# A Mamba block with conditional layer norm: later batches' norm on GpSimd and ScalarE, and a new order of gates, dt products and output products

## The diff under test

For batches 1 to 3, VectorE keeps only `bn_stats` (from batch 2 on one row tile at a time, two scans apart) and `bn_aggr`; GpSimd adds the epsilon, negates the mean, takes the power and makes the shift, and ScalarE normalises the rows. The gates of all passes but the last come 1.5 positions later. The dt products of chunks 2 and 3 of batch 0 are put behind the first dBu products. TensorE gets filler transposes in the first prologue. In the last batch, the output products of the first three chunks are put among the last 14 scans, in `work_ps`, with the last two `yt` in `y_ps`; the last product by C is split in two.

```diff
             put(-99, "dve", "stats", 0, 0)
+            put(-98.9, "dve", "mean", 0, 0)
...
+            put(-87.05, "pe", "warm", 4)
+            put(-86.9, "pe", "warm", 9)
+            put(-84.2, "pe", "warm", 2)
...
-                put_stage((-84.9, -84.5, -83.95, -83.9)[c], "dt", c, 0)
-                put((-84.9, -68.5, -67.5, -66.5)[c], "act", "dt", c, 0)
+                put_stage((-84.9, -84.5, -2.85, -2.8)[c], "dt", c, 0)
+                put((-84.9, -68.5, -66.5, -65.5)[c], "act", "dt", c, 0)
...
-            ln = -85.5 if first else front - 6
-            put(ln, "dve", "stats", 0, b)
-            put(ln + (0.5 if first else 2), "pool", "rstd", 0, b)
-            put(0.5 if first else ln + 4, "dve", "xh", 0, b)
+            if first:
+                put(-86.6, "dve", "stats", 0, b)
+                put(-86.55, "dve", "mean", 0, b)
+                put(-85, "pool", "rstd", 0, b)
+                put(-64, "act", "xh", 0, b)
+            else:
+                for k in range(KT):
+                    put(front - 15 + 2 * k + 0.5, "dve", "stats", k, b)
+                put(front - 7.5, "dve", "mean", 0, b)
+                put(front - 7, "pool", "rstd", 0, b)
+                put(front - 2.5, "act", "xh", 0, b)
...
-                done = max((q + 1) * PASS + SUM_LAG + 1.4, silu_at(b) + 3)
+                done = max((q + 1) * PASS + SUM_LAG + (2.9 if q < BATCHES * C - 1 else 1.4), silu_at(b) + 3)
                 put(done, "dve", "gate", b, c)
-                put_shared(done + 1.1, "yt", c, b, 1.2)
+                if b < last or c < C - 2:
+                    put_shared(done + 1.1, "yt", c, b, 1.2)
+                else:
+                    put_stage(done + 1.1, "yt", c, b)
+                    put(done + 2.3, "act", "yt", c, b)
...
-                put(UNITS + (SUM_LAG + 1 if c < C - 1 else SUM_LAG + 5) + 0.1 * c + 0.01 * i, "pe", "o", i, last, c)
+                put(UNITS + (-14, -11.4, -6.4, SUM_LAG + 5)[c] + (1.4 if c < C - 1 else 0.1) * i, "pe", "o", i, last, c)
...
             if kind == "o" and b == last:
-                bank_of[kind, j, b] = spare[j]
+                bank_of[kind, j, b] = work_ps[j][:]
+                previous[kind, j, b] = holder[j]
+            elif kind == "yt" and (kind, j, b) not in bank_no:
+
+                bank_of[kind, j, b] = y_ps[j % 2][:]
                 previous[kind, j, b] = None
...
                 elif what[0] == "rstd":
                     b = what[2]
-                    pool.wait_ge(ln_step, 3 * b + 3)
+                    if b > 0:
+                        pool.wait_ge(mean_ready, b + 1)
+                        pool.wait_ge(xh_ready, b)
+                        nc.gpsimd.tensor_scalar(var_eps[:], mean_var[:, :, 1], EPS, None, ALU.add).then_inc(eps_added, 1)
+                        nc.gpsimd.tensor_scalar(minus_mean[:], mean_var[:, :, 0], -1.0, None, ALU.mult).then_inc(minus_ready, 1)
+                    pool.wait_ge(eps_added, b + 1)
                     nc.gpsimd.tensor_tensor(rstd[:], var_eps[:], minus_half[:], ALU.pow).then_inc(rstd_ready, 1)
+                    if b > 0:
+                        pool.wait_ge(rstd_ready, b + 1)
+                        pool.wait_ge(minus_ready, b)
+                        nc.gpsimd.tensor_tensor(shift_rows[:], minus_mean[:], rstd[:], ALU.mult).then_inc(shift_ready, 1)
...
-                        if b == last:
-                            pe.wait_ge(scan_done, UNITS)
...
+                elif what[0] == "warm":
+
+                    for _ in range(what[1]):
+                        nc.tensor.transpose(spare[0][:, 0:P], ident[:], ident[:])
...
-                    else:
-                        pe.wait_ge(prod_last, 1)
                     for n in range(2):
+                        if g == G - 1:
+                            pe.wait_ge(prod_last, n + 1)
...
+                if kind == "xh":
+                    act.wait_ge(shift_ready, b)
+                    for k in range(KT):
+                        op = nc.scalar.activation(x_sb[:, k, :], x_sb[:, k, :], ACT.Identity, scale=rstd[:, k:k + 1],
+                                                  bias=shift_rows[:, k:k + 1])
+                    op.then_inc(xh_ready, 1)
+                    return
...
-                    nc.vector.tensor_tensor(prod[:, g % RP].rearrange("p n t -> p (n t)"),
-                                            h[:, g % RH].rearrange("p n t -> p (n t)"), c_rep[:, j, :],
-                                            ALU.mult).then_inc(prod_last, 1)
+                    for n in range(2):
+                        nc.vector.tensor_tensor(prod[:, g % RP, n, :], h[:, g % RH, n, :], c_rep[:, j, n * T:(n + 1) * T],
+                                                ALU.mult).then_inc(prod_last, 1)
```

More of the change, by code:

```diff
@@ L88, in mamba_block @@
         rstd = sb("rstd", [P, KT])
+        minus_mean = sb("minus_mean", [P, KT])
+        shift_rows = sb("shift_rows", [P, KT])
         dtu = sb("dtu", [P, 2, T])
@@ L145, in mamba_block @@
         WIDTH = {"xt": DC, "in": C, "z": KT, "xp": 1, "dt": C, "bct": 1, "du": C, "yt": C, "o": DC}
-        ln_step = sem("ln_step")
+        stats_ready = sem("stats_ready")
+        mean_ready = sem("mean_ready")
+        eps_added = sem("eps_added")
+        minus_ready = sem("minus_ready")
+        shift_ready = sem("shift_ready")
         rstd_ready = sem("rstd_ready")
@@ L303, in group_no @@
             return (b * C + c) * J + j
+        last = BATCHES - 1
         for b in range(BATCHES):
@@ L327, in mamba_block @@
                 put(-1 if b == 0 else (b * C - 1) * PASS + 2 * j + 5, "sp", "load_c", j, b)
-        last = BATCHES - 1
         for c in range(C):
             for i in range(DC):
-                put(UNITS + (SUM_LAG + 1 if c < C - 1 else SUM_LAG + 5) + 0.1 * c + 0.01 * i, "pe", "o", i, last, c)
+                put(UNITS + (-14, -11.4, -6.4, SUM_LAG + 5)[c] + (1.4 if c < C - 1 else 0.1) * i, "pe", "o", i, last, c)
         for i in range(DC):
@@ L831, in stage @@
                     dve.wait_ge(loaded_x, 16 * (b + 1))
[L832 to L835, removed]
+                    if b > 0:
+                        dve.wait_ge(rstd_ready, b)
+                    for k in (j,) if b > 1 else range(KT):
+                        nc.vector.bn_stats(stats[:, k, :], x_sb[:, k, :]).then_inc(stats_ready, 1)
+                elif kind == "mean":
+                    dve.wait_ge(stats_ready, KT * (b + 1))
+                    if b > 1:
+                        dve.wait_ge(xh_ready, b)
                     for k in range(KT):
                         op = nc.vector.bn_aggr(mean_var[:, k, :], stats[:, k, :])
-                    op.then_inc(ln_step, 1)
-                    dve.wait_ge(ln_step, 3 * b + 2)
-                    nc.vector.tensor_scalar(var_eps[:], mean_var[:, :, 1], EPS, None, ALU.add).then_inc(ln_step, 1)
+                    op.then_inc(mean_ready, 1)
+                    if b == 0:
+                        dve.wait_ge(mean_ready, 1)
+                        nc.vector.tensor_scalar(var_eps[:], mean_var[:, :, 1], EPS, None, ALU.add).then_inc(eps_added, 1)
                 elif kind == "xh":
-                    dve.wait_ge(rstd_ready, b + 1)
+                    dve.wait_ge(rstd_ready, 1)
                     for k in range(KT):
```

## The computation

```python
ada = einsum('bc,ec->be', silu(c), ada_w) + ada_b
shift, scale, gate = split(ada, 3, axis=1)
xn = layernorm(x, ln_g, ln_b)
xn = xn * (1.0 + scale[:, None, :]) + shift[:, None, :]
x_in, z = split(einsum('bsd,ed->bse', xn, in_proj_w), 2, axis=-1)
u = silu(causal_conv(x_in, conv_w, 4 taps) + conv_b)
dt_r, B, C = split(einsum('bsd,ed->bse', u, x_proj_w), [64, 80], axis=-1)
dt = softplus(einsum('bsr,dr->bsd', dt_r, dt_proj_w) + dt_proj_b)
# over time: h = h * exp(dt * A) + dt * u * B;  y = sum over the states of h * C
y = (y + u * D_param) * silu(z)
out = x + gate[:, None, :] * einsum('bsd,ed->bse', y, out_proj_w)
```

## The kernel as it stood

| | |
|---|---|
| median of 3 runs | 454.7 us (454.31 to 454.71) |
| the profiled execution's own time / its span | 456.83 us / 455.0 us |
| TensorE matmul busy | 430.5 us (95%) |
| VectorE busy | 369.6 us (81%) |
| GpSimd busy | 324.1 us (71%) |
| ScalarE busy | 290.9 us (64%) |
| mean granted clock of TensorE, as a share of full speed | 0.989 |

### Profiler output for the unedited kernel

One profiled execution on the slowest core, in us unless ns is written; L12 is line 12 of the kernel. 1 busy time (PEld: TensorE's weight loads), 2 busy tenths in 40 slices (PEclk: granted clock), 3 DMA queues, 4 the chain that ended last, 5 costly groups with the idle time before them and its releaser, 6 DMA issues.

```text
span 455.0 us, 8991 instructions
## 1 busy us (share of the span) xinstructions
PE 430.5 (95%) x3637; PEld 314.0 (69%) x3637; DVE 369.6 (81%) x399; ACT 290.9 (64%) x409; POOL 324.1 (71%) x155
## 2 busy tenths in 40 slices
PE   8989997899998999999999799999999999999996
PEld 5436775667676866677678677667667887786872
DVE  2576998979789899978569889987757899898981
ACT  4557995796884655866855455695866677566410
POOL 2012995788787868687688668696787899799770
PEclk9997999999999999999999899999999999999999
DMA  7409500001556200001089300001049700000201
GB/s 277 174 34 369 201 2 1 0 1 8 152 170 188 94 2 0 24 4 4 30 256 216 125 0 2 12 15 6 1 148 249 226 5 3 23 1 1 71 1 46
DMA packets 29112, 35.79 MB, mean 79 GB/s; under 512 B 15184, under 2 KB 17872, under 8 KB 29072
## 3 DMA queue, kind: packets, MB, share of 16 engines
q1 hardware_dynamic: 29072, 35.23, 25.7%
HBM read 30.80 MB, written 4.42 MB: 77 GB/s over the span
## 4 chain that ended last, share of the span: by engine, by line
PE 53%; DVE 20%; POOL 9%; issue 9%; ACT 8%; POOLq 1%; DVEq 0%; ACTq 0%
PE dbu_ps L659 15%; DVE h L891 13%; PE y_ps L672 13%; POOL prod L518 8%; DVE u L854 4%; PE work_ps L584 3%; PE work_ps L589 3%; PE work_ps L618 3%; PE work_ps L599 3%; DVE x_sb L844 2%; PE dbu_ps L618 2%; PE work_ps L532 1%; ACT sz L716 1%; ACT d_a L797 1%; ACT L686 1%
## 5 line engine op out<-in xcount | busy, mean ns | idle before, releaser
L518 POOL TENSOR_TENSOR prod<-h,c_rep 128x1024 f32<-128x1024 f32 x127 | 298.8, 2373 | 81.4 <-DVE h L891 66.7
L891 DVE TENSOR_TENSOR_SCAN h<-d_a,dbu_ps 128x512 f32<-128x512 f32 x256 | 293.2, 1201 | 30.4 <-PE dbu_ps L659 27.9
L797 ACT ACTIVATE d_a<-dt,a_neg 128x512 f32<-128x512 f32 x256 | 177.6, 718 | 90.3 <-DVE h L891 89.8
L659 PEld LDWEIGHTS dbu_ps<-diag,dtu_rows 64*128 64x128 f32 x2048 | 128.7, 189 | 61.0 <-issue 36.3
L659 PE MATMUL dbu_ps<-diag,dtu_rows 64*128 64x128 f32 x2048 | 152.8, 286 | 13.3 <-DVE h L891 12.8
L672 PE MATMUL y_ps<-ident,prod 128*128 128x128 f32 x1024 | 139.0, 279 | 1.0 <-POOL prod L518 1.0
L672 PEld LDWEIGHTS y_ps<-ident,prod 128*128 128x128 f32 x1024 | 112.0, 141 | 26.4 <-issue 12.5
L584 PE MATMUL work_ps<-w_z,xn 128*128 128x512 f32 x60 | 30.3, 605 | 0.0
L854 DVE SCALAR_TENSOR_TENSOR u<-work_ps,vec,u 128x511 f32<-128x511 f32 (+2 forms) x36 | 26.5, 736 | 3.8 <-ACT u L747 3.4
L580 PE MATMUL work_ps<-xn,w_x 128*128 128x512 f32 x48 | 25.2, 606 | 0.0
L907 DVE TENSOR_TENSOR sz<-y_ps,sz 128x512 f32<-128x512 f32 x16 | 11.0, 690 | 17.0 <-PE y_ps L672 16.1
(11 more groups left out here) (90 smaller groups left out, 258.4 us busy)
## 6 DMA issues: line engine op xcount, KB each, us to landing
c_rep<-c_dram SPq DMA_DIRECT2D x32, 512.0 KB, 5.0
diag<-diag_dram SPq DMA_DIRECT2D x48, 128.0 KB, 4.3
x_sb<-in_x_rows SPq DMA_DIRECT2D x4, 512.0 KB, 3.8
xt_sb<-in_x_cols SPq DMA_DIRECT2D x4, 512.0 KB, 3.7
diag_dram<-diag SPq DMA_DIRECT2D x16, 128.0 KB, 7.5
out_cols<-xt_sb SPq DMA_DIRECT2D x8, 256.0 KB, 2.1
diag<-in_ada_w SPq DMA_DIRECT2D x3, 512.0 KB, 6.0
w_x<-in_in_x_w SPq DMA_DIRECT2D x1, 512.0 KB, 6.5
```

Source lines behind the costliest of these rows:

```text
L518: nc.gpsimd.tensor_tensor(prod[:, g % RP].rearrange("p n t -> p (n t)"), h[:, g % RH].rearrange("p n t -> p (n t)"), c_rep[:, j, :], ALU.m ...
L659: op = nc.tensor.matmul(bank[:, k * P:(k + 1) * P], lhsT=rows[lane, k, :], rhs=diag[lane, (b * SETS + j) % RS, k].rearrange("p t n -> p (t ...
L797: nc.scalar.activation(d_a[:, i % RA, :], dt[:, q % RT, :], ACT.Exp, scale=a_neg[:, a_col:a_col + 1]).then_inc(da_ready, 1)
L891: nc.vector.tensor_tensor_scan(h[:, g % RH, n, :], d_a[:, i % RA, :], dbu, 0.0, ALU.mult, ALU.add).then_inc(scan_done, 1)
```

## A guess before measuring

TensorE was taken to bound the kernel in the middle. Boundary gaps 4.8, clock 0.7, end 2.3 and start 0.7 us summed to 8.5 us off 454.7, so 446.2 us, range 442.8 to 450.0.

## Measured

The kernel now needs 1.5% less time.

The kernel takes 448.18 us (median of four runs, 447.67 to 448.71) against 454.7 us before, so 6.5 us less. The ratio of all runs, the profiled ones included, is 0.9847, with a 95% interval of 0.9815 to 0.988. The profiled executions lie further apart, 448.31 us against 456.83 us. That execution of before had two stretches at half of TensorE's clock behind its start-up, 6.8 us from 32.9 us on and 3.4 us from 254.8 us on. Of 13 more runs of the kernel before, the seven with a mean granted clock of 0.996 took 454.4 to 454.9 us, the five with 0.989 took 456.8 to 458.2 us, and one with 0.992 took 456.4 us. By these means (an estimate: the missing share, times 455 us, times two) some 3.6 us ran at half clock in the first group and some 10 us in the second. So some 2 us of what the two traces differ by is not in the medians.

What follows compares the result with a forecast made beforehand.

Steps and rivals of the forecast that it cites:

- The two gaps at the boundaries: Batch boundaries: TensorE's waits for a scan, 1.84 and 3.01 us during VectorE's normalisation bursts, should go, 4.8 us.
- the clock behind them: After the second boundary gap: transposes took 1.06 instead of 0.60 us; keeping TensorE's clock up may give 0.7 us more.
- The end: Last batch: twelve output products run earlier, 4.2 us, but TensorE has little room in the last 14 scans; 2.3 us net.
- the 4.2 us behind the last gate: Tail: output products between the last gate, ended near 444.2, and its transposes at 448.44 now run earlier, 4.2 us.
- the lack of room on TensorE among the last scans: Last 14 scans: for two scans (2.4 us) TensorE needs 1.16 and 1.09 us, so it has little room.
- The 3 us of idle time: Last 14 scans: TensorE's idle time there was counted as about 3 us.
- The start: Start: dt products moved behind, filler on TensorE, first scan about 2.5 us sooner; 0.7 us gain counted.
- The hold-up by ScalarE: Start: ScalarE normalises batch 1 before the skip copy and so holds up the next start of y; no separate size.
- The way to the other side: Boundaries: ScalarE's burst delays exponentials and skip copy, early output products delay input products; near 456.5 us; slower given 0.04.

## Review

### Why the prediction was right in its direction and range, and which of its terms were off

The forecast was 446.2 us, between 442.8 and 450.0 us; measured were 448.18 us against 454.7 us. The main cause is the one it named: at the boundaries of batches 2 and 3 VectorE normalised the next batch's rows in one burst (5.45 and 3.46 us), no scan ran, and TensorE, which bounds the kernel there, waited 1.84 and 3.01 us for one. With everything else changed but this burst left on VectorE the kernel took 455.98 us, 7.8 us more than with it gone; with only the burst moved and nothing else changed it took 450.03 us, 4.9 us less than before. That the total came into the range is partly luck: a gain that the prediction left out (2.6 us) and a larger one at the boundaries made up for two terms that were too high.

- **The two gaps at the boundaries, 4.8 us, and the clock behind them, 0.7 us.** Right in mechanism; 5.5 us together had been forecast, 4.9 us were measured with the burst alone moved and 7.8 us with it alone put back. What separates the two is mostly the clock. From the dBu step for scan 48 to that for scan 160 the traces took 181.7 us with only the burst moved and 181.5 us with the whole change, 188.3 us before, and 190.0 us with the burst alone put back. The 6.7 us of before are its waits (4.85 us) and one stretch of 3.41 us at half clock; the 8.4 us with the burst put back are waits of 2.23 and 2.83 us and two such stretches. By these figures such a stretch costs an estimated 1.7 us, where the prediction put 0.7 us, and it comes in some executions only.
- **Later gates: no term.** This was missed. With the gates put back to their old place the kernel took 450.82 us, so they are worth 2.6 us. They gain in the last batch, where no next batch's projections fill TensorE. From the dBu step for scan 192 to that for scan 240, VectorE waited 1.4 us in front of three early gates and TensorE 1.6 us for the scans behind them; with the later ones neither waited and the stretch took 2.4 us less.
- **The end, 2.3 us net.** Too high. Both halves were foreseen, the 4.2 us behind the last gate and the lack of room on TensorE among the last scans; the second was under-priced. With the old end the kernel took 448.34 us, so the new one is worth 0.2 us, which the runs don't resolve from nothing: the stretch from scan 240 to the last scan grew from 17.5 to 22.1 us, and the tail shrank from 15.4 to 10.8 us. The 3 us of idle time that the prediction counted on TensorE among the last scans were not there. From the dBu step for scan 240 to the last scan it was busy for 19.09 of 19.63 us before, and for all of 18.72 us with the old end in the new kernel.
- **The start, 0.7 us gained.** The sign was wrong, and this is the step that failed. With the whole start put back the kernel took 445.33 us, 2.9 us less than with the change whole. The hold-up by ScalarE was named, but at no price: TensorE waited 2.38 us for the skip copy (ScalarE's product of u by D, with which the sum y starts), which stood behind the normalisation of batch 1, and its next matmuls ran in a stretch of 3.41 us at half clock, by which a dBu step took 0.57 us and a product for z 1.07 us longer. With batch 1's normalisation alone back on VectorE that wait was 0.41 us and the kernel took 444.72 us, 3.5 us less than with the whole change. The first scan came 3.0 us sooner in the two traces, where 2.5 us had been forecast, but that is mostly luck: 5.8 us of half clock stood ahead of it in the trace of before. In an execution with the old start at full clock it came at 36.43 us against 35.69 us, 0.7 us apart.
- **The way to the other side, 456.5 us.** It did not come at the boundaries: from there on TensorE waited for no skip copy, and VectorE waited for no exponential behind ScalarE's burst (4 x 0.59 us). It came at the start, where the same burst costs 3.5 us.

The undone parts add up to 7.7 us (7.8 + 2.6 + 0.2 - 2.9) where 6.5 us were measured. The parts share gaps and stretches of low clock, so their prices need not add up; how the 1.2 us divide stays open.

Why the burst was so long is seen in the same instruction in two places. One `tensor_scalar` of 128x256 took 0.39 to 0.41 us where no product of GpSimd was under way at its start. Where it started near the start of one, it took 2.43 to 2.46 us: in the kernel before and with the burst put back there are six such, and each ended 0.15 us behind the end of GpSimd's product, which itself took 2.35 to 2.44 us (median of all 2.36 us). The first boundary before had two of them and a burst of 5.45 us, the second had one and a burst of 3.46 us. The Trainium skill, in "SBUF — State Buffer", section "SBUF: two separate sides", says that VectorE, in its two-port mode, and GpSimd lock a shared pair of ports for a whole instruction and that the loser is blocked. The trace agrees: one that started with 0.3 us of a product left took 0.45 us and also ended 0.15 us behind it. No row names the mode of the instruction, and no run here took GpSimd's products away to show it by itself.

TensorE's granted clock fell to 1.2 GHz after it had waited for 3.01 us (second boundary before), for 2.83 and 2.23 us (second and first boundary, with the burst left on VectorE), for 2.38 us (start, after) and for 1.92 us (at 85.3 us, with batch 1's normalisation back on VectorE). It did not fall after 1.84 us (first boundary before), nor after a wait of the same 1.92 us at the same step in the kernel after. The 6.8 and 10.2 us at half clock at the old start had no single wait over 0.9 us in the 10 us ahead of them, and another execution with that start had none of it. The Trainium skill, in "TensorE: Matmul & The Clock Gate", section "What's actually happening", says that the moment of the change depends on the phase of a free-running window and so differs from run to run. The runs here agree with that: the same kernel ran at mean clocks of 0.989 and 0.996, some 2 us apart.

### What to carry to other kernels

Price a burst on an engine off the critical path by what waits behind it, and by the clock that the wait may cost: two waits of TensorE, 5 us together, went with 4.9 to 7.8 us here. Where work is handed to an idler engine, look at what stands next in that engine's order: the same four instructions were free for two batches and cost 3.5 us for the first, because a copy that TensorE needed stood behind them. Work taken from the tail of a saturated engine and put among its earlier work only moved the time here (4.6 us from the tail to the last scans): measure the engine's idle time at just those positions first.

### What the runs showed of the hardware that was not expected

- VectorE's fp32 `tensor_scalar` of 128x256 stretched from 0.40 to as much as 2.46 us while GpSimd's two-input product of 128x1024 ran beside it, and ended 0.15 us behind it; the product took 2.35 to 2.44 us, against a median of 2.36 us over all. A scan with one operand in PSUM kept its 1.20 us beside the same products.
- ScalarE normalises the same tile in 0.59 us. The Trainium skill, in "ScalarE: Activation LUTs", section "What ACT_TABLE_LOAD costs", gives 186 ns plus 0.833 ns per column and 93 ns for each pointer operand. An estimate by that page is 0.585 us, and the trace agrees.
- Waits of TensorE of 2.23, 2.38, 2.83 and 3.01 us in the midst of dense work each had 3.41 us at half clock behind them. A wait of 1.92 us ahead of the same dBu step had it in one of the changed kernels and not in another.
